# Softmax mixing kernel: the subtraction of the row maxima split between VectorE and GpSimd

### What does this kernel compute?

```python
def _L0_conv_ref(X, pattern, Wq, bq, Wk, bk):
    pat_k = pattern @ Wk.T + bk
    qry = jnp.einsum('bnld,ed->bnle', X, Wq) + bq
    temperature = jnp.sqrt(jnp.asarray(D, dtype=X.dtype))
    weight = jnp.einsum('kd,bnld->bnlk', pat_k, qry) / temperature
    weight = jax.nn.softmax(weight, axis=3)
    w_X = jnp.einsum('bnlk,kd->bnld', weight, pattern)
    return w_X
...
x = x + _L0_conv_ref(_gn(x), L0_conv_pattern, L0_conv_Wq, L0_conv_bq, L0_conv_Wk, L0_conv_bk)
```

### What was edited?

`largest` writes logits plus bias to `shift_sb` in SBUF instead of back to PSUM, tile 2 first. VectorE then subtracts the maxima of tiles 0 and 1 in place, one instruction each; GpSimd subtracts that of tile 2. TensorE's next logits into a PSUM bank now wait for the maxima and not for the subtraction, and `turn_logits` waits for both subtractions. GpSimd's program runs over steps in which it subtracts for group s and adds for group s-5; its normalization work comes four or five steps later in its own count, and the stores are issued one step later.

```diff
--- before.py
+++ after.py
@@ -31,13 +31,14 @@
 TURN_LAG = 3
 MIX_LAG = 4
 RECIP_LAG = 3
-STORE_LAG = 7
+STORE_LAG = 8
+ADD_LAG = 5
 STORES = HELD + XBUFS
 
 STATS_FROM = (0, 29, 55, 81, 108, 134)
 AHEAD_FROM = 6
 SUM_AT, MEAN_AT, SQUARES_AT, MOMENTS_AT, SCALE_AT = 137, 139, 142, 144, 147
-POOL_VARIANCES_AT, POOL_SQUARES_AT, POOL_RSTD_AT = 133, 136, 141
+POOL_VARIANCES_AT, POOL_SQUARES_AT, POOL_RSTD_AT = 138, 140, 145
 NORM_PE, NORM_DVE, NORM_POOL = 3, 9, 4
 
 
@@ -115,6 +116,8 @@
         logits_ready = sem("logits_ready")
         maxed = sem("maxed")
         shifted = sem("shifted")
+        lowered = sem("lowered")
+        shifted_too = sem("shifted_too")
         logits_turned = sem("logits_turned")
         probs = sem("probs")
         mixed = sem("mixed")
@@ -247,18 +250,31 @@
             own_variances(0)
             squares(0)
             inverse_std(0)
-            for g in range(G):
-                b, k = divmod(g, STEPS)
-                if b + 1 < B:
-                    if k == POOL_VARIANCES_AT:
-                        own_variances(b + 1)
-                    if k == POOL_SQUARES_AT:
-                        squares(b + 1)
-                    if k == POOL_RSTD_AT:
-                        inverse_std(b + 1)
+            def shift(g):
+
+                pool.wait_ge(lowered, g + 1)
+                own = tile(shift_sb, g % RING, 2)
+                pool.tensor_tensor(own, own, top[:, g % RING, 2:3].broadcast_to((P, K)),
+                                   ALU.subtract).then_inc(shifted_too, 1)
+
+            def add(g):
                 wait_group(pool, scaled, g)
                 pool.tensor_tensor(group_columns(g), group_columns(g), y_sb[:, g % RING, :],
                                    ALU.add).then_inc(added, 1)
+
+            for s in range(G + ADD_LAG):
+                if s < G:
+                    b, k = divmod(s, STEPS)
+                    shift(s)
+                    if b + 1 < B:
+                        if k == POOL_VARIANCES_AT:
+                            own_variances(b + 1)
+                        if k == POOL_SQUARES_AT:
+                            squares(b + 1)
+                        if k == POOL_RSTD_AT:
+                            inverse_std(b + 1)
+                if s >= ADD_LAG:
+                    add(s - ADD_LAG)
 
         @block.scalar
         def _(act):
@@ -367,19 +383,21 @@
                 link(b, 9, dve.tensor_tensor(bias_sb[:, :], logit_ps[:, 0, SPARE:SPARE + K], bias_c[:, :], ALU.add))
 
             def largest(g):
-                for t in range(TILES):
-                    own = tile(logit_ps, g % BANKS, t)
-                    last = dve.tensor_tensor_reduce(own, own, bias_sb[:, :], 1.0, LOWEST, ALU.add, ALU.max,
+                wait_group(dve, logits_turned, g - RING)
+                for t in (2, 0, 1):
+                    done = dve.tensor_tensor_reduce(tile(shift_sb, g % RING, t), tile(logit_ps, g % BANKS, t),
+                                                    bias_sb[:, :], 1.0, LOWEST, ALU.add, ALU.max,
                                                     top[:, g % RING, t:t + 1])
-                last.then_inc(maxed, 1)
+                    if t == 2:
+                        done.then_inc(lowered, 1)
+                done.then_inc(maxed, 1)
 
             def shift(g):
-                wait_group(dve, logits_turned, g - RING)
                 dve.wait_ge(maxed, g + 1)
-                dve.tensor_tensor(shift_sb[:, g % RING, :].rearrange("p (t k) -> p t k", t=TILES),
-                                  logit_ps[:, g % BANKS, 0:TILES * K].rearrange("p (t k) -> p t k", t=TILES),
-                                  top[:, g % RING, :].unsqueeze(2).broadcast_to((P, TILES, K)),
-                                  ALU.subtract).then_inc(shifted, 1)
+                for t in (0, 1):
+                    own = tile(shift_sb, g % RING, t)
+                    last = dve.tensor_scalar(own, own, top[:, g % RING, t:t + 1], None, ALU.subtract)
+                last.then_inc(shifted, 1)
 
             def reciprocal(g):
                 wait_group(dve, scaled, g - RING)
@@ -480,7 +498,7 @@
 
             def logits(g):
                 b, k = divmod(g, STEPS)
-                wait_group(pe, shifted, g - BANKS)
+                wait_group(pe, maxed, g - BANKS)
                 if b + 1 < B:
                     if k == MEAN_AT:
                         mean_product(b + 1)
@@ -499,6 +517,7 @@
             def turn_logits(g):
                 wait_group(pe, probs, g - BANKS)
                 pe.wait_ge(shifted, g + 1)
+                pe.wait_ge(shifted_too, g + 1)
                 for t in range(TILES):
                     last = pe.transpose(tile(turn_ps, g % BANKS, t), tile(shift_sb, g % RING, t), ident[:, :])
                 last.then_inc(logits_turned, 1)
```

### What did one profiled run look like?

How to read it: one execution, slowest core, us unless ns; L and a number is a source line. 1 busy time by engine, 2 the same in 40 slices (tenths; PEclk the granted TensorE clock), 3 DMA queues, 4 the chain that set the end, 5 groups by cost and what they waited for, 6 DMA issues and landing times.

```text
span 2512.5 us, 72695 instructions
## 1 busy us (share of the span) xinstructions
PE 2410.4 (96%) x21672; PEld 2407.3 (96%) x21672; DVE 2223.6 (88%) x10958; ACT 2086.8 (83%) x6001; POOL 1227.1 (49%) x1241
## 2 busy tenths in 40 slices
PE   0499999999999999999999999999999999999998
PEld 0499999999999999999999999999999999999998
DVE  6899998999989998999989999899998999877776
ACT  0288888888888888888888888888888888888887
POOL 0154545545555555455455454554555545545454
PEclk9999999999999999999999999999999999999999
DMA  9868886788868888688876888768886787534563
GB/s 391 340 232 296 307 288 245 252 299 299 295 223 275 296 299 294 214 286 299 296 274 222 302 297 292 258 240 298 305 289 233 265 297 270 199 134 171 190 208 125
DMA packets 162383, 665.52 MB, mean 265 GB/s; under 512 B 18256, under 2 KB 18640, under 8 KB 162000
## 3 DMA queue, kind: packets, MB, share of 16 engines
q1 hardware_dynamic: 103680, 424.72, 49.8%
q10 hardware_dynamic: 58320, 236.15, 24.5%
HBM read 424.87 MB, written 235.93 MB: 263 GB/s over the span
## 4 chain that ended last, share of the span: by engine, by line
PE 95%; DMA 2%; DVE 1%; SPq 1%; issue 0%; ACT 0%; POOLq 0%; POOL 0%; DVEq 0%; ACTq 0%
PE logit_ps L495 32%; PE mix_ps L510 32%; PE turn_ps L503 16%; PE xT_ps L478 16%; DMA slab<-in_x_dram 2%; DVE stats L326 1%; SPq L166 1%; PE logit_ps L459 0%; ACT y_sb L280 0%; PE logit_ps L466 0%; POOLq L62 0%; PE logit_ps L453 0%; POOL x_sb L260 0%; DVE logit_ps L372 0%; DVE shift_sb L379 0%
## 5 line engine op out<-in xcount | busy, mean ns | idle before, releaser
L260 POOL TENSOR_TENSOR x_sb<-x_sb,y_sb 128x384 f32<-128x384 f32 x960 | 962.4, 1003 | 917.0 <-ACT y_sb L280 916.4
L372 DVE CUSTOM_DVE_ANT_0 logit_ps<-logit_ps,bias_sb 128x128 f32<-128x128 f32 x3600 | 953.6, 321 | 216.4 <-PE logit_ps L495 198.7
L280 ACT ACTIVATE y_sb<-mix_ps,rsum 128x128 f32<-128x128 f32 x3600 | 1058.3, 365 | 41.4 <-DVE rsum L388 9.2
L495 PE MATMUL logit_ps<-M_sb,xT_sb 128*128 128x128 f32 x7200 | 1002.8, 275 | 1.8 <-DVE shift_sb L379 1.7
L510 PE MATMUL mix_ps<-pat_aug,prob_sb 128*128 128x129 f32 x7200 | 1001.2, 275 | 0.8 <-ACT prob_sb L287 0.8
L495 PEld LDWEIGHTS logit_ps<-M_sb,xT_sb 128*128 128x128 f32 x7200 | 899.7, 192 | 2.6 <-DVE shift_sb L379 2.2
L510 PEld LDWEIGHTS mix_ps<-pat_aug,prob_sb 128*128 128x128 f32 x7200 | 898.4, 192 | 1.4 <-issue 0.8
L273 ACT ACTIVATE xT_sb<-xT_ps 128x384 f32<-128x384 f32 x1200 | 588.5, 490 | 373.2 <-PE xT_ps L478 351.2
L379 DVE TENSOR_TENSOR shift_sb<-logit_ps,top 128x384 f32<-128x384 f32 x1200 | 656.0, 547 | 28.6 <-DVE top L372 0.9
L326 DVE BATCH_NORM_STATS2 stats<-slab 128x6 f32<-128x360 f32 x1280 | 662.0, 529 | 5.9 <-DMA slab<-in_x_dram 5.9
L287 ACT ACTIVATE prob_sb<-turn_ps 128x384 f32<-128x384 f32 x1200 | 599.7, 500 | 3.2 <-PE turn_ps L503 3.2
(11 more groups left out here) (43 smaller groups left out, 72.4 us busy)
## 6 DMA issues: line engine op xcount, KB each, us to landing
slab<-in_x_dram SPq DMA_DIRECT2D x400, 576.0 KB, 6.5
x_sb<-in_x_dram SPq DMA_DIRECT2D x320, 576.0 KB, 4.9
out_dram<-x_sb ACTq DMA_DIRECT2D x320, 576.0 KB, 4.7
out_dram<-slab ACTq DMA_DIRECT2D x80, 576.0 KB, 3.1
Wk_sb<-in_L_conv_Wk_dram ACTq DMA_DIRECT2D x1, 64.0 KB, 4.3
pat_aug<-in_L_conv_pattern_dram ACTq DMA_DIRECT2D x1, 64.0 KB, 5.5
Wq_sb<-in_L_conv_Wq_dram ACTq DMA_DIRECT2D x1, 64.0 KB, 6.7
bq_sb<-in_L_conv_bq_dram ACTq DMA_DIRECT2D x1, 0.5 KB, 8.6
```

The source lines that it names most:

```text
L260: pool.tensor_tensor(group_columns(g), group_columns(g), y_sb[:, g % RING, :], ALU.add).then_inc(added, 1)
L280: last = act.activation(tile(y_sb, g % RING, t), tile(mix_ps, g % BANKS, t, C, W1), ACT.Copy, scale=rsum[:, g % RING, t:t + 1])
L372: last = dve.tensor_tensor_reduce(own, own, bias_sb[:, :], 1.0, LOWEST, ALU.add, ALU.max, top[:, g % RING, t:t + 1])
L495: last = pe.matmul(tile(logit_ps, g % BANKS, t), tile(xT_sb, g % RING, t), M_sb[:, b % 2, :], start=True, stop=True)
```

### How long did it take before?

| | before |
|---|---|
| time, median of 3 | 2515.49 us (2514.18 to 2515.91) |
| profiled execution, its own time | 2514.35 us |
| its span in the trace | 2512.5 us |
| TensorE (PE) busy | 2410.4 us, 96% |
| VectorE (DVE) busy | 2223.6 us, 88% |
| ScalarE (ACT) busy | 2086.8 us, 83% |
| GpSimd (POOL) busy | 1227.1 us, 49% |
| TensorE granted clock | 1.00 |

### What did the forecast say?

TensorE was taken as the bound: 1200 steps of 1.995 us make 2394 us, plus about 121 us of start and tail. With 0 removed and 0 added on its path, the forecast was 2515.5 us, range 2512.5 to 2519.0.

### Did it help?

Change in run time: +3.7%.

The changed kernel takes 2609.43 us (2609.27 to 2610.47) against 2515.7 us before: ratio 1.0374, 95% interval 1.0356 to 1.0392, about 94 us slower. No change had been forecast.

What follows compares the result with a forecast made beforehand.

Steps and rivals of the forecast that it cites:

- TensorE bounds the kernel: Steady part: TensorE busy all 600.00 us of the window, 1.995 us a step; the change adds and removes no matmul.
- about 0.18 us a step less: VectorE: the 547 ns subtraction of three tiles gives way to two of one tile, together 364 ns or less.
- at most 182 ns: VectorE's subtraction of one tile, taken as a third of the 547 ns instruction on three tiles.
- GpSimd needs 1.34 us a step: GpSimd: addition of 1003 ns plus a one-tile subtraction of some 334 ns, leaving 0.66 us of the step free.
- 2.4 us of slack: From a group's maxima, ending at 1002.94, to its turn on TensorE near 1005.4; GpSimd, delayed by one addition at most, meets it.
- The five steps of lag: GpSimd: normalization work delays it once a batch for two or three us, which the lag of its additions takes up.
- The strongest way to slower: VectorE and GpSimd, both subtracting in SBUF, hinder each other; GpSimd's 1.34 us grows 55% to 2.08, about 2611 us; slower 0.06.

### Why was the prediction wrong?

The changed kernel took 2609.43 us where 2515.5 had been forecast. The main cause: VectorE's subtraction with source and destination in SBUF can't run while GpSimd's addition runs. Each step, VectorE stood still until the addition of 1.00 us had ended, and what it had to do after that came late. The first of two subtractions ended 0.08 or 0.09 us behind the addition whether it had begun 0.65 us or 0.98 us before the addition's end; all 1182 that began inside an addition ended 0.08 to 0.15 us behind it. With the two subtractions reading PSUM instead, GpSimd's work unchanged, they took 0.33 to 0.35 us each and the kernel 2516.42 us, as before the change; with GpSimd's addition cut to 8 columns they took 0.28 us on average and the kernel 2513.65 us; the changed kernel took 2609.43 us with 0.54 us on average.

This is what the Trainium skill, in "SBUF — State Buffer", section "Who interferes with whom", describes: VectorE in a two-port performance mode and GpSimd share one pair of SBUF ports, held by whichever issues first for its whole instruction, while the other "fully blocks". The Trainium skill's "VectorE: DVE Perf Modes", section "Mode 2×_2P — use both read ports for one tensor", counts a float32 `tensor_scalar` from SBUF to SBUF among the operations that enter such a mode, and one that reads PSUM not. By that rule the change turned an operation that couldn't be blocked into one that can; the traces agree (0.27 us free, up to 1.08 us behind the addition, 0.33 to 0.35 us from PSUM). A source in SBUF alone isn't enough. Of two VectorE instructions in one addition of the changed kernel, both with source and destination in SBUF, the sum (TENSOR_REDUCE) runs as fast as elsewhere and the copy does not:

```profile
714.17 1.00 POOL L262 TENSOR_TENSOR x_sb<-x_sb,y_sb 128x384 f32<-128x384 f32 x1
```

```profile
714.30 0.45 DVE L368 TENSOR_REDUCE spread_sum<-spread 128x32 f32<-128x320 f32 x1
714.78 0.47 DVE L354 COPY by_channel<-spread_sum 128x128 f32<-128x128 f32 x1
```

The copy, 0.23 us elsewhere, ends at 714.78 + 0.47 = 715.25, 0.08 us behind the addition (715.17). With both statistics instructions of a step ahead of the subtraction, the 182 second ones, which read and write SBUF, all began inside an addition and took 0.51 to 0.52 us, as elsewhere. So the instructions that stand still are the subtraction, the copy and the scaling of the matrix `M_sb` (0.25 us, but 0.35 us in an addition of the kernel with the subtractions from PSUM), each from SBUF to SBUF, as the rule has it; the ports themselves no run here shows. Of the other order the traces show less than a full block: with all three subtractions on VectorE, an addition that began 0.08 us after a subtraction of 0.27 us took 1.04 us, 0.04 us more than alone, though 0.19 us of the subtraction were left; the spans of GpSimd in a profile are rough.

Step by step:

- TensorE bounds the kernel, with 1.995 us a step; the change can only cost, and only if a helper becomes slower. This held as a frame: 95% of the chain was TensorE before, and in the changed kernel TensorE's mix waited 183 times for ScalarE's exponential, which stood behind a scaling that waited for VectorE's late reciprocal.
- VectorE gets about 0.18 us a step less to do, two subtractions of at most 182 ns. This step failed, and it decided the outcome. The two instructions measured 536 ns on average, and VectorE was busy for 2551.7 us instead of 2223.6. The larger error was to cost each engine by itself, as if moving the data to SBUF left VectorE's and GpSimd's durations independent. The smaller one was the 182 ns, a third of a 547 ns row that read PSUM: a subtraction of one tile took 281 ns from SBUF with the addition cut short, and 340 ns from PSUM. That VectorE would have less to do held only where nothing stood in its way: with the addition cut short it was busy for 2044.3 us, 0.15 us a step less than before, in good part because the maxima became cheaper, which had not been reckoned.
- GpSimd needs 1.34 us a step and has 0.66 us free. It needs 0.40 + 1.00 = 1.40 us. Right within 5%, and harmless: with the same GpSimd program and the subtractions from PSUM nothing was lost. But the free time didn't protect, as the addition now lay in a loop with VectorE.
- GpSimd's part of the subtraction has 2.4 us of slack before TensorE turns the logits. TensorE's turn never became the wait that counts, but that slack was reckoned for one group's path. It says nothing of a loop that repeats each step: end of addition, subtractions, reciprocal, first maximum, GpSimd's subtraction, next addition. That loop is 1.99 to 2.00 us, TensorE's pace exactly.
- The five steps of lag take up GpSimd's normalization work. By itself this held: with the subtractions reading PSUM and the same GpSimd program, nothing was lost. It failed together with the standstill. After the loop was relieved by moving the second statistics instruction, 16 us over the kernel before remained, and the intervals that are still long, 2.6 to 3.0 us, lie at that work.
- The strongest way to slower is that the two engines hinder each other, GpSimd's step growing to 2.08 us, 2611 us. The hindrance was named and the number is near 2609, but by another road: GpSimd's instructions didn't grow (400 and 1004 ns), VectorE's did, and most of the loss falls on the steps with a second statistics instruction. So the nearness of the number is chance. Its probability, 0.06 for all ways to slower, was far too low for something that the change newly made possible in every step.

The size: of the 94 us, 77 come from the 182 steps in which VectorE has a second statistics instruction behind its standstill, 182 x 0.42 = 76 us; with that instruction ahead of the subtraction the kernel took 2532.3 us. The remaining 16 or 17 us lie, by the intervals in the trace, around the normalization work of seven batches (about 2.9 us each, of which the kernel before has 0.9 us itself). No run took that part away by itself, but it was gone too with the subtractions reading PSUM and with the addition cut short. The other steps lose almost nothing, only because their loop of 1.99 to 2.00 us happens to equal TensorE's step: when the subtraction of all three tiles stayed on VectorE in SBUF and GpSimd only added, a mean step was 2.44 us and the kernel took 3045.1 us.

### What carries over to other kernels?

Before an operand is moved from PSUM to SBUF, look at what GpSimd runs at that moment: a cheaper instruction in isolation (0.28 instead of 0.34 us here) can stand still behind a GpSimd instruction of 1.00 us. A spread of durations on one shape (271 to 1080 ns) whose ends line up with another engine's ends is a standstill that the profile books as busy time; then look for the loop it closes, and what stands behind it in the engine's order. Work that doesn't depend on the blocked instruction goes ahead of it, where it costs nothing: this alone was worth 77 us.

### What did the runs show that had not been expected?

A subtraction of one 128x128 tile takes 0.28 us from SBUF and 0.34 us from PSUM. Two of them, which overlap a little, keep VectorE busy for 572.1 / 1200 = 0.48 us a step or 716.6 / 1200 = 0.60 us, against 0.547 us for one instruction on three tiles: handing a third to GpSimd saves VectorE 0.07 us from SBUF and costs it 0.05 us from PSUM. The maxima ran faster with their result in SBUF, 274 ns against 321 ns, and reading the accumulator behind them 79 ns against 143 ns. And the exclusion reaches into a step at its worst place: where GpSimd's addition could slip between VectorE's subtractions, the kernel lost 21%.

The sign could have been read in the trace of the kernel before. Its scaling of `M_sb`, from SBUF to SBUF, takes 0.25 us when no addition runs beside it in the changed kernel. Here it began inside an addition (1598.90 to 1599.90), took 0.51 us and ended 0.09 us behind it:

```profile
1598.90 1.00 POOL L260 TENSOR_TENSOR x_sb<-x_sb,y_sb 128x384 f32<-128x384 f32 x1 [1.12 <-ACT y_sb L280]
```

```profile
1599.48 0.51 DVE L363 TENSOR_SCALAR M_sb<-A_sb,rstd 128x128 f32<-128x128 f32 x1
```
